# Shared zero rings in layer 3's windows, and a 9 to 3 split of a scan step's products between VectorE and GpSimd

**Profiler page.** How to read it: one execution, slowest core, us unless ns; L and a number is a source line. 1 busy time by engine, 2 the same in 40 slices (tenths; PEclk the granted TensorE clock), 3 DMA queues, 4 the chain that set the end, 5 groups by cost and what they waited for, 6 DMA issues and landing times. The chain is left out here.

```text
span 29325.3 us, 154457 instructions
## 1 busy us (share of the span) xinstructions
PE 20680.3 (71%) x40480; PEld 5440.4 (19%) x40480; DVE 22742.6 (78%) x11896; ACT 14208.0 (48%) x17185; POOL 20738.0 (71%) x5029
## 2 busy tenths in 40 slices
PE   7778477784777837778477784777837778377783
PEld 1121111211112111121111211112111121111211
DVE  8969689696896967969679696896968969689696
ACT  5545255452554525545255452554525545255452
POOL 7949379493794937949379493794937949379493
PEclk8989689896898868989689886898968989689896
DMA  4525345253452534525345253452534525345253
GB/s 113 132 69 140 71 114 131 69 139 72 114 131 69 139 71 114 130 70 139 72 114 130 70 139 72 114 131 69 139 72 114 132 68 140 71 114 132 68 140 71
DMA packets 1062501, 3078.22 MB, mean 105 GB/s; under 512 B 325824, under 2 KB 344160, under 8 KB 1053168
## 3 DMA queue, kind: packets, MB, share of 16 engines
q1 hardware_dynamic: 1061616, 3068.35, 44.8%
HBM read 1275.36 MB, written 165.22 MB: 49 GB/s over the span
## 5 line engine op out<-in xcount | busy, mean ns | idle before, releaser
L727 DVE TENSOR_TENSOR_SCAN arena<-ps,arena 128x1024 f32<-128x1024 f32 x6144 | 13933.6, 2317 | 577.5 <-ACT ps L653 247.3
L567 PE MATMUL ps<-arena,scan_consts 128*32 128x512 f32 x24576 | 11913.5, 647 | 3035.9 <-POOL arena L764 3034.3
L764 POOL TENSOR_TENSOR arena<-arena 128x2048 f32<-128x2048 f32 x3072 | 13847.4, 4548 | 0.0
L653 ACT ACTIVATE ps<-arena 128x1024 f32<-128x1024 f32 x6144 | 6796.4, 1108 | 5475.0 <-DVE arena L727 5462.1
L710 DVE TENSOR_TENSOR arena<-ps,arena 128x2048 f32<-128x2048 f32 x2048 | 4678.5, 2284 | 1239.5 <-ACT ps L638 1229.8
L567 PEld LDWEIGHTS ps<-arena,scan_consts 128*32 128x32 f32 x24576 | 2612.0, 118 | 12662.5 <-issue 7582.4
L756 POOL TENSOR_TENSOR arena<-arena 128x2048 f32<-128x2048 f32 x1024 | 4657.0, 4548 | 317.1 <-DMA arena<-arena 258.0
L744 POOL TENSOR_TENSOR arena<-arena,xs 96x1024 f32<-96x1024 f32 x512 | 1346.5, 2631 | 2477.3 <-ACT arena L623 2477.3
L551 PE MATMUL ps<-xs,arena 96*128 96x512 f32 (+1 forms) x4096 | 2814.7, 837 | 318.0 <-DVE arena L710 285.7
L638 ACT ACTIVATE ps<-arena 128x1024 f32<-128x1024 f32 x2048 | 2081.3, 1016 | 443.9 <-DMA arena<-arena 387.8
L561 PE MATMUL ps<-ys,scan_consts 96*96 96x512 f32 x2048 | 1458.1, 841 | 849.8 <-ACT ys L668 849.8
(11 more groups left out here) (112 smaller groups left out, 12296.7 us busy)
## 6 DMA issues: line engine op xcount, KB each, us to landing
arena<-arena SPq DMA_DIRECT2D x3072, 512.0 KB, 8.8
arena<-rows_scratch SPq DMA_DIRECT2D x2048, 512.0 KB, 4.9
rows_scratch<-arena SPq DMA_DIRECT2D x256, 128.0 KB, 6.3
gate_scratch<-arena SPq DMA_DIRECT2D x64, 384.0 KB, 3.4
arena<-gate_scratch SPq DMA_DIRECT2D x64, 384.0 KB, 5.8
xs<-x_in SPq DMA_DIRECT2D x8, 3072.0 KB, 23.5
out<-arena SPq DMA_DIRECT2D x64, 384.0 KB, 3.0
fold_scratch<-arena SPq DMA_DIRECT2D x8, 2916.0 KB, 16.5
```

What stands on the lines that cost most here:

```text
L567: mm = pe.matmul(ps[32 * q:32 * q + 32, YBANK + half, :], state_sum, ring[:, P % RING, u, half * T:(half + 1) * T], start=False, stop=r == ...
L653: act.activation(decay_bank(U), dt_rep[:, dt_slot[g], :], ACT.Exp, scale=neg_a[:, col:col + 1])\
L727: v.tensor_tensor_scan(state, flip(decay_bank(U), k), state, 0.0 if first else carry[:, p, u:u + 1], ALU.mult, ALU.add).then_inc(S.h_made, 1)
L764: pool.tensor_tensor(ring[:, P % RING], ring[:, P % RING], c_rep[:, 2 * n:2 * n + 2, :], ALU.mult)\
```

**Timings so far.**

| what | value |
|---|---|
| median of 3 runs | 29318.18 us |
| profiled execution, its own time | 29327.25 us |
| profiled execution, span | 29325.3 us |
| VectorE (DVE) busy | 22742.6 us, 78% |
| GpSimd (POOL) busy | 20738.0 us, 71% |
| TensorE (PE) busy | 20680.3 us, 71% |
| ScalarE (ACT) busy | 14208.0 us, 48% |
| within 1200 to 1300 us (a scan) | POOL 100.00, DVE 95.13, PE 78.54, ACT 54.76 us busy of 100 |
| a scan step, start of the same product in two steps | 1213.77 and 1289.99 us, so 76.2 us |
| VectorE's waits in that step | 1.52, 0.62, 0.67, 0.28, 0.44 and 0.51 us |

**Reference program.**

```python
# scan (layers 0 and 2), for each of K=4 directions, C=192 channels, N=16 states
def step(h, inp):
    dt_t, B_t, C_t, x_t = inp
    h = h * jnp.exp(dt_t[..., None] * A[None]) + (dt_t * x_t)[..., None] * B_t[:, :, None, :]
    return (h, jnp.einsum('bkcn,bkn->bkc', h, C_t))

# layer 3, for nw in (4, 8, 12), s = H // nw, k = s + H % nw
patches = xc[:, :, hi][..., hi]
u3 = patches.transpose(0, 1, 3, 5, 2, 4).reshape(N, C * k * k, nw * nw)
u4 = u3.reshape(-1, C, k, k)
a = _se(_conv1x1(u4, w2, b2), wse1, wse2) + _dwconv3x3(u4, wpos, bpos)
```

**Change tried.** In layer 3 neighbouring patches share a row of zeros, and the last column of a row is the first of the next (rows of k + 1 in place of k + 2); each of the nine multiply-adds runs over the k rows of every patch, k * (k + 1) elements, in place of one flat stretch with the rows of zeros. In the scan the third pair of a step's second half has its u made by VectorE, so 9 pairs on VectorE and 3 on GpSimd. With it go the counts that the engines wait for, both readers of a dx tile are waited for before it is loaded again, the projection for the step after next is put one VectorE product later, and ScalarE's copies of z at p = 8 stand after a decay in place of before it; the copy of dx for the added pair follows the decay at p = 6.

```diff
-    ON_VECTOR = (True, True, False, False, True, True)
-    VEC_BEFORE = tuple(sum(ON_VECTOR[:r]) for r in range(6))
+    ON_VECTOR = ((True, True, False, False, True, True), (True, True, True, False, True, True))
+    VEC_BEFORE = tuple(tuple(4 * h + sum(ON_VECTOR[h][:r]) for r in range(6)) for h in range(2))
...
-        return 8 * s + 4 * h + VEC_BEFORE[r]
+        return 9 * s + VEC_BEFORE[h][r]
...
+    def on_vector(P):
+        return ON_VECTOR[P // 6 % 2][P % 6]
...
                     if g >= 3:
-                        if ON_VECTOR[LAST_OF[q]]:
-                            sp.wait_ge(S.d_copied, vector_pairs(last_pair(g - 3)) + 1)
-                        else:
-                            sp.wait_ge(S.u_pool, pool_pairs(last_pair(g - 3)) + 1)
+                        for r in (FIRST_OF[q], LAST_OF[q]):
+                            P = 6 * (g // 3 - 1) + r
+                            if on_vector(P):
+                                sp.wait_ge(S.d_copied, vector_pairs(P) + 1)
+                            else:
+                                sp.wait_ge(S.u_pool, pool_pairs(P) + 1)
...
                     if p == 7:
-                        pe.wait_ge(S.u_vector, vector_pairs(P + 1))
+                        pe.wait_ge(S.u_vector, vector_pairs(P + 2))
                         project(s + 2, 0)
...
                     if p == 2:
                         copy_z(s + 1, 1)
+                        copy_dx(P + 2)
+                    if p == 6:
+                        softplus(s + 1)
+                    decays(2 * P + 2)
                     if p == 8:
                         copy_z(s + 2, 0)
-                    if p == 6:
-                        softplus(s + 1)
-                    if r == 2:
                         copy_dx(P + 2)
-                    decays(2 * P + 2)
                     if r == 2 and P >= 6:
                         store_y(P // 6 - 1)
-                    if r in (5, 3, 4):
+                    if r in (5, 3, 4) or p == 6:
                         copy_dx(P + 2)
                     keep_last(P)
                     decays(2 * P + 3)
...
-                    if r in (0, 5):
+                    if r in (0, 5) and not on_vector(P + 3):
                         make_u(P + 3)
...
-    KP = k + 2
-    LU, LP = P2 * kk, P2 * KP * KP
+    KP = k + 1
+    LU, LP = P2 * kk, P2 * KP * KP + 2 * KP + 2
...
-    acc = cv.take(128, LP)
+    acc = cv.take(128, P2 * k * KP)
...
-                lo, n = KP + 1, LP - 2 * KP - 2
+                dst = acc.rearrange("p (n r) -> p n r", n=P2)
                 for j in range(9):
-                    off = lo + (j // 3 - 1) * KP + j % 3 - 1
-                    src, dst, tap = pad[:, off:off + n], acc[:, lo:lo + n], w["dw"][:, j:j + 1]
+                    off = j // 3 * KP + j % 3
+                    src, tap = pad[:, off:off + P2 * KP * KP].rearrange("p (n r) -> p n r", n=P2)[:, :, 0:k * KP], w["dw"][:, j:j + 1]
...
-                v.tensor_tensor(uc4, uc4, acc4[:, :, 1:k + 1, 1:k + 1], ALU.add).then_inc(S.joined, 1)
+                v.tensor_tensor(uc4, uc4, acc4[:, :, :, 0:k], ALU.add).then_inc(S.joined, 1)
```

More of the change, by code:

```diff
@@ L718, in make_h @@
                     if u == 0:
-                        if ON_VECTOR[r]:
+                        if on_vector(P):
                             v.wait_ge(S.u_vector, vector_pairs(P) + 1)
@@ L731, in _ @@
                 for P in range(LAST):
-                    if P + 1 < LAST and ON_VECTOR[(P + 1) % 6]:
+                    if P + 1 < LAST and on_vector(P + 1):
                         make_u(P + 1)
@@ L1301, in layer3_windows @@
     out = (t.xs[0:CB, 0:L], t.xs[0:CB, L:2 * L], fold12)[n_win]
-    pad4 = pad.rearrange("p (n y x) -> p n y x", n=P2, y=KP)
-    acc4 = acc.rearrange("p (n y x) -> p n y x", n=P2, y=KP)
+    pad4 = pad[:, 0:P2 * KP * KP].rearrange("p (n y x) -> p n y x", n=P2, y=KP)
+    acc4 = acc.rearrange("p (n y x) -> p n y x", n=P2, y=k)
     uc4 = uc.rearrange("p (n y x) -> p n y x", n=P2, y=k)
```

**Outcome.** The kernel now needs 1.2% less time.

The kernel takes 28954.22 us (median of 4 runs, 28936.86 to 28961.32) against 29318.56 us: a ratio of 0.9875, 95% interval 0.9857 to 0.9892, or 364 us less.

A forecast was written before the change was run, and what follows sets the result against it. VectorE was taken to bound layer 3's window ends and, replacing GpSimd, the scan steps. Gains of 260 us in layer 3 and 20 us in the scans, added up, took 29318.56 us to 29040 us, range 28780 to 29300.

The forecast's parts named there:

- Layer 3: End of each window's 3x3 stage on VectorE: 3460 fewer elements for each of eight taps, 260 us gained over eight images.
- the length of a step: Scans, 256 steps: 76.2 us before and 77.0 us after, between 75.5 and 77.5; put at 20 us gained.
- The first tap: Layer 3's first multiplication on VectorE: 3 us an image saved, an estimate at 0.9 ns an element.
- GpSimd's product would stay hidden: Layer 3: GpSimd's 17.17 us product still ends before the last tap, so nothing eats the gain.
- Which engine sets a scan step: Scans: GpSimd, never idle, drops to about 71.9 us a step; VectorE, working 74.4 us, becomes the bound.
- The two new waits: Scan step, VectorE waiting for ScalarE: about 1.4 us behind softplus and table loads, about 1.2 us behind the copies of z.
- 20 us gained: Scans: the gain set down for all 256 steps, each a gain or loss of less than a microsecond.

**Why the prediction was right in its outcome, and which of its terms were off.**

**The main cause.** Layer 3's shorter sums give two thirds of the gain. With the new layer 3 alone the kernel took 243 us less than before, with the new scans alone 117 us less, and the two make 360 of the 364 us measured. The predicted 29040 us lies 86 us above the measured 28954 us, inside the range of 28780 to 29300 us. That it is so near is in part luck, as the paragraph on the length of a step shows.

**Layer 3: 260 us forecast, 243 us measured; the step held.** In layer 3's windows the zero rings are shared and the sums of the 3x3 convolution skip the rows of zeros. The gain was priced as 3460 elements fewer for each of eight multiply-adds, at 1.07 ns each, with VectorE alone on the path to the end of a window. Five sums of 8688 elements took 46.48 us before and five of 6480 take 34.98 us, and over all shapes the eight multiply-adds save 28.9 us an image where 29.6 us were forecast. The first tap, a multiplication without the sum, was put at 3 us and saves 1.8 us. With the zero rings shared but the sums left flat, 0.68 of the elements were saved and 0.69 of the time (168 of 243 us). The forecast that GpSimd's product would stay hidden held too: in the third window it ends at 3460.7 us, and the last three sums at 3474.5 us.

**Which engine sets a scan step: right.** The scans' products u were shared 8 to 4 between VectorE and GpSimd and are now shared 9 to 3. The forecast was that GpSimd, never idle, would get slack and VectorE would become the bound. GpSimd's product with C had 0.0 us of idle time before it and now has 983 us; VectorE is busy 97.42 of 100 us in a scan where it was 95.13. In a middle step of a scan GpSimd was busy for all of the 76.84 us and is busy for 72.5 of 76.46 us now (71.9 us were forecast). What shows the change of the bound is a relief of ScalarE: with relu in place of softplus, which saves two table loads a step, the kernel before the change gains nothing clear of noise (ratio 0.9997, 0.9985 to 1.0008), and the kernel after it 340 us. (Relu leaves the softplus function out of the computation.)

**The two new waits: right in place, near in size.** Two waits of VectorE for ScalarE were forecast in a step: 1.4 us behind the softplus and its tables, and 1.2 us behind the copies of z, the projection for a later step; the trace shows 1.23 and 1.32 us. With relu the first is gone, and the scans get 314 us shorter over 240 steps. The second stays at 1.32 us; its cause is read from the trace, and no run moved the copies of z alone. The Trainium skill, "ScalarE: Activation LUTs", section "What ACT_TABLE_LOAD costs", gives about 1283 ns for a load, the same for every set; the trace agrees, with 1.28 us for each of the two. The same section adds a drain of about 1380 ns to every switch of sets, and here the trace differs: in the scan step read after the change the decay before the load ends at 1251.34 us, the load runs from 1251.36 to 1252.64 us, and the softplus starts at 1252.65 us. These two waits, 2.55 us a step, are one reason why the change of the scans gives so little: GpSimd was relieved of a product of 4.5 us a step, VectorE took over one of 2.2 us, and its waits fell only from 4.9 to 2.6 us a step (idle time before its scans and products over 256 steps, without the 36 us at the start of each of 16 scans).

**The length of a step: the term that was mis-sized.** The forecast took 76.2 us from a single step and set 77.0 us after the change against it, and then wrote down 20 us gained, which was not what those two numbers say (0.8 us more a step would be 205 us lost). By its own numbers the sum would have been 29318 - 260 + 205 = 29263 us, 309 us above the measured time; that 29040 us came closer was luck and not mechanism. The measured gain of the scans is 117 us. Both lengths were off. Over the 14 middle steps of all 16 scans a step took 75.8 to 78.2 us before, 76.84 us on average, so 76.2 us was a short one; after the change it takes 76.46 us on average. VectorE works 71.9 us and waits 5.0 us of a middle step before, where 72.2 and 4.0 us were assumed; after the change it works 73.9 us and waits 2.6 us, where 74.4 and 2.6 us were forecast. So the sum of the waits after the change was right, and the waits before it were put too low: VectorE, held by GpSimd, had 5.0 us of idle time to give.

**A term that was missing: the two ends of a scan.** GpSimd lagged behind VectorE before the change, and its backlog was paid once a scan. Behind the last VectorE scan there were 14.1 us on average until the last y was copied, and now there are 10.0 us, 66 us less over 16 scans. But it is the same backlog that had let VectorE run ahead in a scan's first step: that step took 73.3 us before, and 76.4 us now, 49 us more over 16 scans. The last step fell from 71.1 to 69.6 us, 23 us over 16 scans, and the 14 middle steps by 0.38 us each, 85 us over 16 scans. But for rounding that is the 124 us that the profiles show for all scans, and the middle steps have the largest part: they were as long as GpSimd's 76.84 us of work and are now as long as VectorE's work and its two waits. The backlog alone is worth little: with the ninth product given to VectorE only in a scan's last step the same 66 us went behind the last scan, but the steps took 31 us longer because VectorE did the product there, and the time fell by only 23 us (ratio 0.9991, 0.9982 to 1.0001), which is not clear of noise.

**What to carry to other kernels.**

When two engines share a loop's work and an operation moves from the one that sets the round to the other, the round goes from the giver's work to the receiver's work plus its waits for a third engine, if the giver keeps slack: count those waits, since the receiver's slack has hidden them so far. Take a loop's base length from the mean of many rounds, not from one. Count the two ends of the loop as well: what the lagging engine still owes when the loop ends, and the lead that the other one took in the first round. In a stage where one engine runs a flat sum over padding, time follows the elements, so count the padding first.

**What the runs showed of the hardware that was not expected.**

GpSimd's product in the attention is the same work in all kernels, 5832 elements, yet it got faster as VectorE's instruction beside it got shorter: 17.17, 15.61 and 14.86 us beside sums of 9.3, 7.7 and 7.0 us (8688, 7190 and 6480 elements). And one of VectorE's last three sums is 9.6 us longer than the other two. The three sums of that place, as ns of the shortest, the middle and the longest, before and after:

```profile
L1419 DVE SCALAR_TENSOR_TENSOR arena<-arena x3: 9258/9268/18836, 3482.8 to 3511.0; 128x8688 f32<-128x8688 f32 x3
...
L1424 DVE SCALAR_TENSOR_TENSOR arena<-arena x3: 6957/6969/16535, 3443.9 to 3467.5; 128x6480 f32<-128x6480 f32 x3
```

The long one is the second. GpSimd's product starts 1.9 us after the start of the first sum, and in all three kernels it ends 9.8 us after that first sum has ended. So the two take turns: GpSimd's product stands until the running sum is over, and then the next sum stands while GpSimd works. What is recorded as the length of either includes the time in which it stood. The Trainium skill, "SBUF — State Buffer", section "Who interferes with whom", says that a VectorE instruction with two SBUF inputs contends with a GpSimd instruction that reads SBUF. These sums read two SBUF operands, and the trace agrees. VectorE's product in the scans reads one operand from PSUM, and it takes 2.28 us on average beside a GpSimd that is always busy and 2.29 us beside one that is not.

TensorE's mean granted clock was 0.847 before and 0.809 after the change, and its waits for VectorE grew at the projections, from 286 to 2126 us; the kernel got faster all the same. In the steps of a scan VectorE's waits end on ScalarE's copies of dx (1221 us in all), and GpSimd's idle time before its product with C on ScalarE as well (975 of 983 us), so neither waits there for TensorE.
